# Attention moved from a stage of its own into the gate/up stage, and the down projection cut in five segments

### What does this kernel compute?

```python
def reference(x, Wq, Wk, Wv, Wo, w_gate, s_gate, w_up, s_up, w_down, s_down):
    # x: (4, 2048, 4096) f32; 32 heads of 128, 8 key/value heads; weights of the FFN are int32
    xn = _layernorm(x, axis=-1)
    # attention
    q, k, v = rope(heads(xn @ Wq)), rope(kv_heads(xn @ Wk)), kv_heads(xn @ Wv)
    scores = einsum('bhqd,bhkd->bhqk', q, repeat(k, 4)) / sqrt(128)
    attn = softmax(where(causal, finfo.min, scores), axis=-1)
    s = einsum('bhqk,bhkd->bhqd', attn, repeat(v, 4)) -> (b, t, 4096) @ Wo
    # FFN, inner size 11008
    g = (xn @ w_gate.T) * s_gate
    u = (xn @ w_up.T) * s_up
    f = ((silu(g) * u) @ w_down.T) * s_down
    return x + s * silu(f)
```

### What was edited?

Attention loses its stage. Head h is computed during the pair of gate/up jobs number h+1: behind each product (a slot; 12 of the 14 slots of a pair) TensorE makes the values and denominator matmuls of the pair of key blocks scored two slots before, and the scores of the next one. The two halves of a pair of key blocks are first added on VectorE, so that one matmul with ones does for both. Products of gate/up have four PSUM banks in place of eight; two hold scores, one the denominator, one the values. Weight sums have five buffers in place of seven. The finished heads go to HBM behind the gate/up results, and come back as a sixth segment of the ring, which the output projection reads. The down projection has five segments (8, 9, 9, 9, 8 chunks), each loaded whole during the one before, one operand behind each of the jobs 1 to 7; 10 of the 16 chunks of the last ring segment come so, and 6 behind the last down job. Partial sums no longer live in the weight buffer. Buffers are laid out anew.

```diff
-SEGN = [11, 11, 11, 10]
-SEGP = [0, 11, 22, 33]
+SEGN = [8, 9, 9, 9, 8, 16]
+SEGP = [0, 8, 17, 26, 35, 43]
+NSEG = 5
-J_O = J_D + 64
+J_O = J_D + 16 * NSEG
-LAG = 4
+P0 = 1
+LAG = 2
...
+def slot_of(J, k):
+    return 7 * (J - J_GU) + k
+
+def score_at(sl):
+    h, r = (sl - 3) // 14 - P0, (sl - 3) % 14
+    if not 0 <= h < NH or r == 4 or r == 13:
+        return None
+    return 12 * h + (r if r < 4 else r - 1)
+
+def bank_of(J, k):
+    return (7 * J + k) % (4 if J_GU <= J < J_D else 8)
...
         def wsum(J, k):
-            s = (5 * J + k) % 7
-            return SUMS[:, s * 2048:s * 2048 + 128 * nchunk(J)]
+            return SUMS[:, k * 2048:k * 2048 + 128 * nchunk(J)]
...
GpSimd (loads)
-                if q == 15 and s < 3:
-                    for k in range(4):
                         eng.wait_ge(S["pe_prod"], 7 * J + k + 1)
-                        h_load(k, *LATE[s + 1])
...
-                if q == 1 and s < 3:
-                    for k in range(7):
-                        for p0, n in EARLY[s + 1]:
-                            h_load(k, p0, n)
+                if s < NSEG and 1 <= q <= 7:
...
+                    for p0, n in (pieces(SEGP[s + 1], SEGN[s + 1]) if s + 1 < NSEG else O_EARLY):
+                        h_load(q - 1, p0, n)
...
TensorE
+            def scores(n):
+                h, g, jp = STREAM[n]
...
+                    eng.wait_ge(S["ac_exp"], n)
...
+                for m in range(2):
+                    ko = key_at(2 * jp + m)
+                    b = SC_BANK + m
+                    mm = eng.matmul(PS[:, b * 512 + ql:(b + 1) * 512], kbuf[:, ko:ko + 128],
+                                    qbuf(g)[:, ql:512], start=True, stop=True)
+                mm.then_inc(S["pe_sc"], 1)
+
+            def weighted(n):
...
+                for m in range(2):
+                    j = 2 * jp + m
+                    vo = (j // 2 + (0 if j % 2 else 8)) * 128
+                    eng.matmul(PS[:, PV_BANK * 512 + ql:(PV_BANK + 1) * 512], vbuf[:, vo:vo + 128],
+                               ptp(n)[:, m * 512 + ql:(m + 1) * 512], start=(j == 0), stop=(j == 2 * last + 1))
+                eng.wait_ge(S["dv_pair"], n + 1)
+                mm = eng.matmul(PS[:, SUM_BANK * 512 + ql:(SUM_BANK + 1) * 512], ones_t[:],
+                                pair_sum(n)[:, ql:512], start=(jp == 0), stop=(jp == last))
+                mm.then_inc(S["pe_pv"], 1)
...
             def product(J, k, lhs):
-                if J >= 1 and k in (1, 3, 4):
+                if J_GU < J < J_D or (J == J_GU and k >= 4):
+                    if k in (0, 4, 6):
+                        eng.wait_ge(S["ac_e"], {0: 3 * J, 4: 3 * J + 1, 6: 3 * J + 2}[k])
+                    else:
+                        eng.wait_ge(S["dv_c"], {1: 8 * J - 4, 2: 8 * J - 1, 3: 8 * J, 5: 8 * J + 1}[k])
...
+                if J_GU <= J < J_D:
+                    weighted(score_at(slot_of(J, k) - LAG))
+                    scores(score_at(slot_of(J, k)))
...
ScalarE
+            for J in range(NJ):
+                kd = kind(J)
+                for k in range(7):
+                    if k in (0, 2, 3):
+                        copy(J, (0, 2, 3).index(k))
+                    if kd == "U" and k == 0:
+                        gate_act(J - 1)
+                    if kd in ("G", "U"):
+                        expo(score_at(slot_of(J, k)))
...
VectorE
+            def add_pair(n):
...
+                if masked(g, jp):
+                    eng.wait_ge(S["po_mask"], masks_upto(h, g, jp))
+                else:
+                    eng.wait_ge(S["ac_exp"], n + 1)
...
+                eng.tensor_add(pair_sum(n)[:, ql:512], ptp(n)[:, ql:512], ptp(n)[:, 512 + ql:1024]).then_inc(S["dv_pair"], 1)
+
+            def attend(sl):
+                n = score_at(sl - LAG)
+                if n is not None and n % 12 in (3, 11):
+                    divide(2 * (n // 12) + (1 if n % 12 == 11 else 0))
+                n = score_at(sl - LAG - 1)
+                if n is not None and n % 24 == 23:
+                    head_sums(n // 24)
+
+            for J in range(NJ):
+                kd = kind(J)
+                for k in range(7):
+                    if kd in ("G", "U"):
+                        add_pair(score_at(slot_of(J, k) - 1))
+                    if k == 0:
+                        sums(J + 1, 0)
+                    elif k == 1:
+                        sums(J + 1, 1)
+                    elif k == 2:
+                        c_21(J)
+                    elif k == 3:
+                        c_12(J)
...
+                    elif k == 4:
+                        c_1(J)
+                        sums(J + 1, 2)
+                    elif k == 5:
+                        c_11(J)
...
+                        sums(J + 1, 3)
+                    else:
+                        c_22(J)
...
+                        sums(J + 1, 4)
+                    if kd in ("G", "U"):
+                        attend(slot_of(J, k))
```

More of the change, by code:

```diff
@@ L312, in _, with mask @@
-            LATE = {1: (18, 4), 2: (29, 4), 3: (40, 3)}
-            for J in range(J_D, J_O):
+            def mask(n):
+                if n is None:
+                    return
+                h, g, jp = STREAM[n]
+                if not masked(g, jp):
+                    return
+                pp = jp - 4 * g
+                eng.wait_ge(S["ac_exp"], n + 1)
+                block_p = ptp(n).rearrange("p (c q) -> p c q", q=512)[:, :, pp * 128:(pp + 1) * 128]
+                eng.tensor_mul(block_p, block_p,
+                               mask_t.rearrange("p (c q) -> p c q", q=128)).then_inc(S["po_mask"], 1)
@@ new lines, in _ @@
+            for J in range(J_GU + 2):
+                raw_load(J)
+            eng.wait_ge(S["const_in"], 80)
+            for J in range(J_GU, J_D):
+                for k in range(7):
+                    if k == 3 and J + 2 <= J_D:
+                        raw_load(J + 2)
+                    if J == J_D - 1:
+                        if k == 0:
+                            eng.wait_ge(h_out[0], 16 * ((SEGN[0] + 1) // 2))
+                            eng.wait_ge(h_out[1], 16 * (SEGN[0] // 2))
+                        if k == 4:
+                            raw_load(J_D + 1)
+                        eng.wait_ge(S["pe_prod"], 7 * J + k + 1)
+                        h_load(k, 0, SEGN[0])
+                    mask(score_at(slot_of(J, k)))
@@ L314, in _ @@
+            for J in range(J_D, NJ):
                 s, q = seg_of(J), (J - J_D) % 16
-                if q == 15 and s < 3:
-                    for k in range(4):
+                if J == J_O - 1:
+                    for k in range(7):
+                        if k == 4:
+                            raw_load(J + 2)
                         eng.wait_ge(S["pe_prod"], 7 * J + k + 1)
-                        h_load(k, *LATE[s + 1])
+                        for p0, n in O_LATE:
+                            h_load(k, p0, n)
+                    continue
+                if J + 2 < NJ:
@@ L319, in _ @@
                     raw_load(J + 2)
[L320 to L324, removed]
-                if q == 1 and s < 3:
-                    if s == 0:
+                if s < NSEG and 1 <= q <= 7:
+                    if s == 0 and q == 1:
                         eng.wait_ge(h_out[0], 16 * 22)
                         eng.wait_ge(h_out[1], 16 * 21)
-                    for k in range(7):
-                        for p0, n in EARLY[s + 1]:
-                            h_load(k, p0, n)
@@ L333, in _ @@
[L333 to L344, removed]
@@ L345, in _ @@
-            for J in range(J_O + 2, NJ):
-                raw_load(J)
+                        eng.wait_ge(S["c_out"], 16 * 16)
+                    for p0, n in (pieces(SEGP[s + 1], SEGN[s + 1]) if s + 1 < NSEG else O_EARLY):
+                        h_load(q - 1, p0, n)
             eng.wait_ge(raw_in[0], 16 * (NJ // 2))
@@ new lines, in ctx_store, with kv_load @@
+            def ctx_store(c):
+                eng.wait_ge(S["dv_cs"], 5 * (c + 1))
+                eng.dma_start(h_hbm[NP + c, :, :].rearrange("p (k j) -> p k j", j=512), spread(17)).then_inc(S["c_out"], 16)
+            def kv_load(kvh, half, sem):
+                for dst, src in ((kbuf, k_hbm), (vbuf, v_hbm)):
+                    eng.dma_start(dst.rearrange("p (o r c) -> p o r c", o=2, r=2)[:, :, half, :],
+                                  src[kvh, :, :].rearrange("p (o r c) -> p o r c", o=2, r=2)[:, :, half, :]
+                                  ).then_inc(sem, 16)
@@ new lines, in q_load @@
+            def q_load(h, g):
+                eng.dma_start(qbuf(g), q_hbm[h, :, g * 512:(g + 1) * 512]).then_inc(q_in[g], 16)
+            for k in range(3):
+                eng.wait_ge(k_out[k], 16 * (11 if k < 2 else 10))
+                eng.wait_ge(v_out[k], 16 * (11 if k < 2 else 10))
+            for b in range(4):
+                eng.wait_ge(q_out[b], 16 * NQ)
+            kv_load(0, 0, S["kv_lo"])
+            kv_load(0, 1, S["kv_hi"])
```

(111 more changed lines are left out.)

382 lines of the change are left out of this document (134 added, 248 removed).

### What does the profiler show before the change?

One profiled execution on the slowest core, in us unless ns is written; L12 is line 12 of the kernel. 1 busy time (PEld: TensorE's weight loads), 2 busy tenths in 40 slices (PEclk: granted clock), 3 DMA queues, 4 the chain that ended last, 5 costly groups with the idle time before them and its releaser, 6 DMA issues.

```text
span 4910.6 us, 63402 instructions; the slowest of 8 cores (4885.5 to 4910.6 us)
## 1 busy us (share of the span) xinstructions
PE 4781.0 (97%) x22896; PEld 2210.2 (45%) x22896; DVE 2903.9 (59%) x3846; ACT 914.9 (19%) x1361; POOL 333.2 (7%) x530
## 2 busy tenths in 40 slices
PE   6999999999999999999999998999999999999999
PEld 3444444444444444444444443444444444554444
DVE  5422788755555555555555555455766776777666
ACT  3200000111111111111111111220101125775000
POOL 0000000000000000000000001000010002443000
PEclk8999999999999999999999999999999999999999
DMA  8723355555555555555555557667686764111886
GB/s 138 135 47 61 68 109 109 109 101 109 101 111 105 111 103 111 104 111 104 106 109 101 109 101 195 141 155 189 149 215 149 179 162 112 39 48 40 195 196 167
DMA packets 163423, 589.71 MB, mean 120 GB/s; under 512 B 29840, under 2 KB 88976, under 8 KB 135728
## 3 DMA queue, kind: packets, MB, share of 16 engines
q0 software_dynamic: 41344, 410.67, 46.1%
q1 hardware_dynamic: 121776, 174.99, 10.7%
HBM read 850.24 MB, written 106.56 MB: 195 GB/s over the span
## 4 chain that ended last, share of the span: by engine, by line
PE 92%; DMA 4%; ACT 2%; DVE 1%; issue 1%; POOL 0%; ACTq 0%; DVEq 0%; POOLq 0%; SPq 0%
PE PS L536 77%; PE PS L486 4%; PE PS L497 4%; PE PS L578 2%; PE PS L601 2%; PE PS L602 2%; DMA RAW<-wd 2%; DMA RG<-h_hbm 2%; ACT RG L725 1%; DMA SUMS<-x_tiles 1%; ACT RG L634 0%; PE PS L472 0%; DVE SUMS L954 0%; DMA p_hbm<-RAW 0%; DVE bnst L741 0%
## 5 line engine op out<-in xcount | busy, mean ns | idle before, releaser
L536 PE MATMUL PS<-RG,SUMS 128*128 128x512 bf16 x12880 | 2824.9, 380 | 49.3 <-DVE SUMS L790 27.2
L536 PEld LDWEIGHTS PS<-RG,SUMS 128*128 128x128 bf16 x12880 | 1262.8, 98 | 1581.8 <-issue 72.8
L536 PE MATMUL PS<-RG,RAW 128*128 128x512 bf16 x5152 | 1143.3, 379 | 4.5 <-DVE RG L812 4.5
L536 PEld LDWEIGHTS PS<-RG,RAW 128*128 128x128 bf16 x5152 | 504.4, 98 | 613.9 <-issue 7.3
L790 DVE TENSOR_TENSOR SUMS<-RAW 128x2048 bf16<-128x2048 bf16 (+2 forms) x182 | 200.3, 1101 | 467.2 <-DMA RAW<-wg 214.4
L899 DVE TENSOR_TENSOR EA<-PS,EA 128x512 f32<-128x512 f32 x182 | 125.7, 691 | 495.1 <-ACT EA L683 495.1
L679 ACT ACTIVATE EA<-PS 128x512 f32<-128x512 f32 x182 | 108.3, 595 | 1510.7 <-PE PS L536 1491.1
L903 DVE TENSOR_TENSOR EA<-EA 128x512 f32<-128x512 f32 x182 | 125.9, 692 | 379.2 <-ACT EA L685 379.2
L725 ACT ACTIVATE RG<-PS 128x1024 bf16<-128x1024 f32 (+3 forms) x384 | 304.8, 810 | 100.0 <-PE PS L578 96.2
L683 ACT ACTIVATE EA<-PS 128x512 f32<-128x512 f32 x182 | 108.7, 597 | 969.0 <-PE PS L536 956.4
L954 DVE RECIPROCAL SUMS<-PS 128x512 f32<-128x512 f32 x64 | 214.8, 3356 | 114.0 <-PE PS L602 113.6
(11 more groups left out here) (81 smaller groups left out, 2761.1 us busy)
## 6 DMA issues: line engine op xcount, KB each, us to landing
RAW<-wg POOLq DMA_DIRECT2D x43, 2048.0 KB, 15.8
RAW<-wu POOLq DMA_DIRECT2D x43, 2048.0 KB, 15.9
RAW<-wd POOLq DMA_DIRECT2D x48, 1408.0 KB, 11.7
h_hbm<-RG SPq DMA_DIRECT2D x43, 896.0 KB, 4.3
RAW<-wq POOLq DMA_DIRECT2D x16, 2048.0 KB, 16.1
p_hbm<-RAW SPq DMA_DIRECT2D x64, 512.0 KB, 3.3
RAW<-wo POOLq DMA_DIRECT2D x16, 2048.0 KB, 14.3
RAW<-p_hbm SPq DMA_DIRECT2D x48, 512.0 KB, 4.9
```

The source lines that it names most:

```text
L536: mm = eng.matmul(bank((7 * J + k) % 8), lhs[:, c * 128:(c + 1) * 128], opnd(k, u), start=(c == 0), stop=(c == nchunk(J) - 1))
```

### How long did it take before?

| | |
|---|---|
| time, median of 3 runs | 4934.75 us (4912.59 to 5664.97) |
| profiled execution, its own time | 4912.13 us |
| its span | 4910.6 us |
| TensorE matmul busy | 4781.0 us, 97% |
| VectorE busy | 2903.9 us, 59% |
| ScalarE busy | 914.9 us, 19% |
| GpSimd busy | 333.2 us, 7% |
| DMA moved | 589.71 MB, mean 120 GB/s |
| chain that ended last | TensorE 92%, DMA 4%, ScalarE 2%, VectorE 1% |

### What was predicted before the run?

The prediction took TensorE as the limit, busy without a break through gate/up. Its terms, 94 + 31 - 12 = 113 us off about 4920 us, gave a forecast of 4808 us, range 4765 to 4872.

### Did it help?

Faster: a run takes 1.5% less time than it did.

The changed kernel takes 4848.01 us (median of 4 runs) against 4923.67 us of the kernel before. The ratio is 0.9852, interval 0.9817 to 0.9887: 1.5% faster. The profiled execution spans 4846.3 us; the sum had said 4808 us. The interval lies clear of 1, so the gain is real, and small.

The account below looks back on a forecast made before the run.

Parts of the forecast that it names:

- 325 us back for 419: Attention: hiding its work behind gate/up products returns 325 us for the 419 us stage, 94 us less.
- 14 us allowed for narrow tiles and waits: Attention inside gate/up: 14 us allowed on top of 311 us of TensorE work placed behind gate/up products.
- 40 of 58 us per pair: Gate/up: VectorE's work rises from about 26 us in a 48 us pair to about 40 of 58 us.
- The way that the forecast named for losing the gain: Gate/up: VectorE sits on masked exponentials while owing a bank; 3.5 us per pair over 32 pairs, time about 4920 us.
- 28 + 3 us from entries and clock: Down projection and output projection entry: 28 us less TensorE idling, and 3 us more from a clock that does not dip.
- 12 us for stalls of shorter jobs: Down projection: 12 us lost as a fifth segment adds 16 evictions and partial-sum round trips, VectorE and DMA queues near full.
- 18 us of entry waits: Down projection entry and output projection: about 18 us of TensorE idling expected to be left after the change.
- 113 were forecast: Whole kernel: total gain, 94 us from attention plus 31 from idling and clock minus 12 for stalls.

### Why was the prediction right in its direction and its range, and 40 us off in its centre?

The forecast was 4808 us (4765 to 4872), with 0.68 on faster by over 2% and 0.27 on within 2%; measured were 4848 us and 1.5%, which is the second. The time fell inside the range, but the range was not drawn for what happened: the kernel lost time by a way that the forecast did not name, and gained a little more than forecast elsewhere, so that it stayed inside is in part luck.

**The main cause of the 40 us.** The output projection, which the forecast took over unchanged but for a short wait at its entry, is where the time was lost: from the end of the down projection to the end of the kernel core 1, the slowest, took 484 us, 93 us more than its 390 before. About 15.5 us are idle at the entry; 52 us are TensorE's later waits for VectorE's weight sums, and 20 us of the other 25 are the lower clock with them (1702 matmuls at 228 ns against 216). The two cores that ended early paid 27 of the 93 us, at the entry, and not the rest. The reason for the rest is a loop that keeps itself going. In each output job VectorE makes four final multiplies and adds, which wait for small loads, and five weight sums for the next job. The change moved the third and fourth weight sum one multiply-and-add further back and the fifth one two, behind the last, and the end of the fifth also releases the next weight load. When VectorE is once late, small loads and weight load are issued together, the small ones take 15 to 17 us in place of 4 to 5, and VectorE is late again: jobs of about 30 us where TensorE needs 24.2 (the slow rhythm, below). With those multiplies and adds put behind all the weight sums, and nothing else altered, every core ran at 24.2 us a job from the second job on and the lowest run was 4787.66 us.

**It takes two things: a late start, and weight sums behind operations that wait for loads.** The late start came with the change; the order was there before, and the change made it worse. The new order in the kernel before made no difference (ratio 1.0002, 0.999 to 1.0014). The same kernel, new order included, with its first small loads also held back until 14 us into the first job took up the slow rhythm on all eight cores and lost about 55 us. In the changed kernel the output projection follows straight on the down projection, so its first small loads are issued 12 us into the first job, beside the last ring chunks and a weight load, and took 26 to 28 us; before, attention left the DMA engines quiet (0.15 of their time). With seven sum buffers put back, six of eight cores were still slow. With half of each weight load left out none was. With the old order put back in the changed kernel three of eight cores kept 24.2 us a job and five slipped to some 27 us, so undoing the reorder is not enough once the start is late. A changed kernel with only its start made early was not run, and why two cores of eight recovered from the same late start is not shown.

**The collision.** The Trainium skill, page "DMA: Bandwidth & Descriptors", section "Issuing engines are not separate DMA queues", states that transfers started by ScalarE, SyncE or GpSimd all run on the same 16 DMA engines and interleave. The traces agree: the 256 KB loads of SyncE took 15.2 us beside GpSimd's 2 MB weight load, 4.1 us when issued 4 to 7 us ahead of it, and 8.0 us beside a weight load of half the size.

**Attention behind gate/up: right, a little too cautious.** The forecast brought 325 us back for 419; the trace shows 311 us, the bare columns of two and a half passes at 216 ns, so 108 us gained instead of 94. The 14 us allowed for narrow tiles and waits were not there: TensorE had no idle time between 1200 and 2600 us. With both halves multiplied by ones again the down projection began 63 us later, against 62 us by columns.

**VectorE in gate/up: right.** Forecast were 40 of 58 us per pair, 69%; 964 of 1400 us were busy, 69%. The way that the forecast named for losing the gain, VectorE waiting on masked exponentials while it owes a bank, did not cost TensorE anything: pair sums waited 77.5 us for masks in all, inside the slack of two slots.

**The down projection: the gain was undersized.** The forecast had 28 + 3 us from entries and clock and took off 12 us for stalls of shorter jobs. The stage took 1050 us in place of 1099, so 49 us: 38 us less idle (46 to 8 us) and 11 us from the clock (4817 matmuls at 216.3 ns in place of 218.6), where the forecast had 3 for the clock. The entry of the output projection gave back 15.5 us of idle on core 1, which leaves 33 against 19; with the lower clock beside the pauses it gave back 27 us on a core without the loop, which leaves about 20. VectorE at 78% and the DMA engines at 0.83 were near full, as forecast, and cost TensorE 3 us in 1020.

**The step that failed** is that the sum ended there. It gave the output projection one term, part of 18 us of entry waits, and looked for trouble from VectorE's order only where attention had gone in, though the diff reordered VectorE's output jobs too. What the loop cost is read from the cores without it: core 2 went from 4909.1 to 4783.5 us, 126 us gained where 113 were forecast, and core 1 ended 63 us later than core 2. So 13 us gained beyond the forecast and 63 lost to the loop make, within 1 us, the 64 us that core 1 gained, 49 short of the 113; the forecast started from 4920 us and the trace of before spans 4910.6, which brings the 49 to 40.

### What carries over to other kernels?

Where an engine works in order, an operation that waits for a load should stand behind everything that other engines or later transfers wait for: moving the final multiplies and adds of the output jobs behind the weight sums took the slowest core from 4848 to 4788 us in the best run, 60 us, with the same work and the same bytes. When a change takes away a stage, look at what the next stage found quiet because of it (here the DMA engines), and ask whether that stage recovers from a late start or only keeps an early one. And when the cores run the same program, compare them before anything else: two cores among eight ended some 60 us early, and in another run it was two others, which showed that the slow part was a state and not a fixed cost.

### What did the runs show of the hardware?

- The same 128 KB loads took 4.9 us (median) on one core, where they went out 4 to 7 us ahead of a 2 MB load, and 16.6 us on another in the same execution, where both went out within 1 us of each other.
- GpSimd's mask multiplies (128x256 bf16) took 679 ns on average in the attention stage before, where VectorE mostly ran reciprocals of PSUM, and 835 ns inside gate/up, where it also runs bf16 sums of two SBUF operands (medians 667 and 736 ns). The Trainium skill, page "SBUF — State Buffer", section "SBUF: two separate sides", says that VectorE and GpSimd share a port pair which one of them holds for a whole instruction, and that VectorE instructions with two SBUF inputs are among those that contend, against a GpSimd instruction that reads SBUF, as these multiplies do. The longer masks agree with it, but no run here isolates the port, and nothing of it reached TensorE.
- Short groups of matmuls between long products cost their columns and nothing more, narrow ones too. On core 1, products with the full group of five behind them began at 1016.71 and 1021.24 us, 4.53 us apart, which is 3.45 us for the product and 5 times 0.216 us. With a group of three at 384 columns and two at 128 the next product began 4.06 us later (1029.98 to 1034.04), which is 3.45 us and 0.6 us by columns.
